# Two-bank maxima, a score ring that also carries the turned tiles, value bursts two steps back, and late steps of layer 1

### What does this kernel compute?

```python
# layer 0: 16 heads of 8
scores = einsum('bqhd,bkhd->bhqk', q * HEAD_DIM**-0.5, k)
out = einsum('bhqk,bkhd->bqhd', softmax(scores), v) @ Wo.T + bo
# layer 0 experts: silu(gate) * up, width 128, top 2 of softmax(t @ Wg.T + bg)
# layer 1 attention: heads normalised, scores between the 8 features of a head, over all 1024 rows
scores = einsum('bnsh,bnsk->bnhk', q, k / sqrt(S))
# layer 1 experts: gelu, width 512, top 2 of router
x = x + attn(xn) + experts(xn)
```

### Which lines change?

- Banks: 4 for blocks of the maxima, 3 for the score ring, 1 for the values. The separate bank for turned tiles is gone: turned maxima, turned outputs and ranks take their turns in the score ring, in a fixed order.
- One VectorE reduction reads two banks (two heads) and writes two maxima.
- Both value bursts (256 queries each) of a step are issued two steps later: one after the second head, one after the fourth. Before, the first half came one step later, the second two.
- ScalarE, not VectorE, copies the ranks of layer 0.
- The last batch's layer-1 steps from u = 17 run after the last batch's experts instead of beside those of the batch before.

```diff
-A_BANK, A_RING = 0, 3
-S_BANK, S_RING = 3, 3
-PV_BANK, AUX_BANK = 6, 7
+A_BANK, A_RING, A_READ = 0, 4, 2
+S_BANK, S_RING = 4, 3
+PV_BANK = 7
...
+def score_ring():
+    order = []
+    for y in range(B * Z):
+        for s in range(KT):
+            order += [("score", y * NB + s * GH + h) for h in range(GH)]
+            if s == 2 and y + 1 < B * Z:
+                order.append(("maxima", y + 1))
+            if s == 4 and y:
+                order.append(("out", y - 1))
+            if (y % Z, s) == (3, 7):
+                order.append(("ranks", y // Z))
+    order.append(("out", B * Z - 1))
+    return order
...
+        LATE = 17
+        def is_late(b, u):
+            return b == B - 1 and u >= LATE
...
# ScalarE
+            def copy_ranks(b):
+                act.wait_ge(ranks_ready[0], b + 1)
+                if b:
+                    act.wait_ge(rows_ready[0], b)
+                act.activation(ranks[:, :], psum[:, s_bank("ranks", b), 0:(NT + 1) * E], ACT.Copy).then_inc(ranks_copied[0], 1)
...
-                            if h == 1 and s == 3 and (z + 1 < Z or not last):
-                                copy_max(b, z + 1)
-                            if h == 2 and s == 5 and b * Z + z >= 1:
+                            if h == 3 and s == 2 and (z + 1 < Z or not last):
+                                copy_max(b * Z + z + 1, s_bank("maxima", b * Z + z + 1))
+                            if h == 3 and s == 4 and b * Z + z >= 1:
                                 stage_out(b * Z + z - 1)
+                            if (z, s, h) == (4, 0, 0):
+                                copy_ranks(b)
...
# TensorE
-                if before >= 0 or not turn_first:
-                    pe.wait_ge(amax_done, (b * Z + y) * NA + before + 1)
+                if j % A_READ == 0 and (before >= 0 or not turn_first):
+                    pe.wait_ge(amax_done, (b * Z + y) * (NA // A_READ) + before // A_READ + 1)
...
-                            if h == 1 and s == 2:
+                            if h == 1 and step >= 2:
                                 values(step - 2, 0)
-                            if h == 1 and step >= 2:
-                                values(step - 2, 1)
-                        if step and s != 1:
-                            values(step - 1, 0)
+                        if step >= 2:
+                            values(step - 2, 1)
...
             layer1(B - 1, True)
+            for u in range(LATE, TILES + 2):
+                layer1_step(B - 1, u)
...
# VectorE
-                dve.wait_ge(ascores, (b * Z + y) * NA + j + 1)
-                return dve.tensor_reduce(mpart[:, y % 2, kh, h, qt:qt + 1], psum[:, A_BANK + j % A_RING, :], AX.X, ALU.max).then_inc(amax_done, 1)
+                dve.wait_ge(ascores, (b * Z + y) * NA + j + A_READ)
+                bank = A_BANK + j % A_RING
+                dve.tensor_reduce(mpart[:, y % 2, kh, h:h + A_READ, qt], psum[:, bank:bank + A_READ, :], AX.X, ALU.max).then_inc(amax_done, 1)
```

More of the change, by code:

```diff
@@ L93, in ring_before, with s_bank @@
     return max(i for i in range(count) if i % ring == j) - count
+def score_ring():
[11 more added lines that the diff above has]
+    return order
+S_ORDER = score_ring()
+S_PLACE = {entry: i for i, entry in enumerate(S_ORDER)}
+def s_bank(kind, n):
+    return S_BANK + S_PLACE[kind, n] % S_RING
 def max_place(j):
@@ L319, in two_layers @@
         N_LATE, LATE_BANK = N_SETUP, A_BANK + A_RING
-        LATE_RING = AUX_BANK - LATE_BANK
+        LATE_RING = PV_BANK - LATE_BANK
         F_GROUPS, F_RING = 2 * NCH // 4, 6
@@ L749, in _, with copy_max @@
             batch(B - 1, True)
[L751 to L755, removed]
+            def copy_max(y, bank):
+                act.wait_ge(nm_turned, y + 1)
+                act.wait_ge(nm_stored[y % 2], y // 2 * 16 * NM_DMAS)
+                act.activation(nmT[:, y % 2, :], psum[0:SPLIT * GH * QT, bank, 0:P // 2].bitcast(BF16),
                                ACT.Copy).then_inc(nm_copied, 1)
@@ L759, in _ @@
                 if i == NA // 2 // GH:
-                    copy_max(0, 0)
+                    copy_max(0, PV_BANK)
                 act.wait_ge(wT_ready, 2 + i + 1)
@@ L779, in stage_out @@
                     act.wait_ge(norm_done, y)
-                o = psum[:, AUX_BANK, :].rearrange("p (n c) -> p n c", n=QT * GH)
+                o = psum[:, s_bank("out", y), :].rearrange("p (n c) -> p n c", n=QT * GH)
                 act.activation(o_st[:, y % O_RING, :].rearrange("p (n c) -> p n c", c=VW), o[:, :, 0:VW], ACT.Copy).then_inc(o_staged, 1)
+            def copy_ranks(b):
[3 more added lines that the diff above has]
+                act.activation(ranks[:, :], psum[:, s_bank("ranks", b), 0:(NT + 1) * E], ACT.Copy).then_inc(ranks_copied[0], 1)
             def attention(b, last):
@@ L792, in attention @@
                             act.wait_ge(scores, b * Z * NB + z * NB + n + 1)
-                            act.activation(probs[:, step % PSLOTS, h, :], psum[:, S_BANK + n % S_RING, :],
+                            act.activation(probs[:, step % PSLOTS, h, :], psum[:, s_bank("score", (b * Z + z) * NB + n), :],
                                            ACT.Exp).then_inc(exp_done, 1)
@@ L895, in layer1 @@
                     if not last:
-                        layer1_step(b + 1, u)
+                        if not is_late(b + 1, u):
+                            layer1_step(b + 1, u)
                         if u == TILES:
@@ L1012, in max_block, with turn_max, s_bank_read @@
                           ring[rows, g, 1, h % HH, kh * BANK:(kh + 1) * BANK], start=True, stop=True).then_inc(ascores, 1)
-            def turn_max(b, y):
-                pe.wait_ge(nm_ready, b * Z + y + 1)
-                pe.transpose(psum[:, AUX_BANK, 0:P // 2].bitcast(BF16), nm[:, y % 2, :], ident_bf[:, :]).then_inc(nm_turned, 1)
+            def turn_max(y, bank):
+                pe.wait_ge(nm_ready, y + 1)
+                pe.transpose(psum[:, bank, 0:P // 2].bitcast(BF16), nm[:, y % 2, :], ident_bf[:, :]).then_inc(nm_turned, 1)
+            def s_bank_read(kind, n):
+                i = S_PLACE[kind, n] - S_RING
+                if i < 0:
+                    return
+                kind, n = S_ORDER[i]
+                if kind == "score":
+                    pe.wait_ge(exp_done, n + 1)
+                elif kind == "maxima":
+                    pe.wait_ge(nm_copied, n + 1)
+                elif kind == "out":
+                    pe.wait_ge(o_staged, n + 1)
+                else:
+                    pe.wait_ge(ranks_copied[0], n * 3 + 1)
             pe.wait_ge(unit_loaded[0], 16 * UNIT_DMAS)
@@ L1025, in _ @@
                     if y and j == NA // 2:
-                        turn_max(0, 0)
+                        turn_max(0, PV_BANK)
             pe.wait_ge(wT_copied, 3 + N_LATE)
@@ L1046, in values, with turn_out @@
                     t.then_inc(pv_done, 1)
-            def turn_out(y, maxima):
+            def turn_out(y):
                 pe.wait_ge(o_copied, y + 1)
-                if y:
-                    pe.wait_ge(o_staged, y)
-                pe.wait_ge(nm_copied, maxima)
+                s_bank_read("out", y)
                 for k in range(QT):
-                    t = pe.transpose(psum[:, AUX_BANK, k * P:(k + 1) * P], oT[:, k * P:(k + 1) * P], ident[:, :])
+                    t = pe.transpose(psum[:, s_bank("out", y), k * P:(k + 1) * P], oT[:, k * P:(k + 1) * P], ident[:, :])
                 t.then_inc(o_turned, 1)
@@ L1070, in attention @@
                             n = s * GH + h
-                            before = ring_before(n, S_RING, NB)
-                            if (b * Z + z) * NB + before >= 0:
-                                pe.wait_ge(exp_done, (b * Z + z) * NB + before + 1)
+                            s_bank_read("score", (b * Z + z) * NB + n)
                             rows = slice(h // HH * HALF, h // HH * HALF + ROWS_USED)
-                            pe.matmul(psum[:, S_BANK + n % S_RING, :], ring[rows, g, 1, h % HH, s * P:(s + 1) * P],
+                            pe.matmul(psum[:, s_bank("score", (b * Z + z) * NB + n), :], ring[rows, g, 1, h % HH, s * P:(s + 1) * P],
                                       ring[rows, g, 0, h % HH, half * QH:(half + 1) * QH], start=True, stop=True).then_inc(scores, 1)
@@ L1079, in attention @@
                                 max_block(b, y, n, False)
-                            if h == 1 and s == 2:
+                            if h == 1 and step >= 2:
                                 values(step - 2, 0)
-                            if h == 1 and step >= 2:
-                                values(step - 2, 1)
-                        if step and s != 1:
-                            values(step - 1, 0)
-                        if (z, s) == (4, 2):
-                            pe.wait_ge(ranks_copied[0], b * 3 + 2)
+                        if step >= 2:
+                            values(step - 2, 1)
```

(45 more changed lines are left out.)

### What does the profiler show before the change?

How to read it: one execution, slowest core, us unless ns; L and a number is a source line. 1 busy time by engine, 2 the same in 40 slices (tenths; PEclk the granted TensorE clock), 3 DMA queues, 4 the chain that set the end, 5 groups by cost and what they waited for, 6 DMA issues and landing times.

```text
span 1260.0 us, 27237 instructions
## 1 busy us (share of the span) xinstructions
PE 1150.8 (91%) x9393; PEld 565.6 (45%) x9393; DVE 881.4 (70%) x1929; ACT 839.1 (67%) x1559; POOL 407.3 (32%) x880
## 2 busy tenths in 40 slices
PE   3789999999999999999999998899799999999990
PEld 2523222222232222222222225788677777777760
DVE  6778999999999999999999911365444343644021
ACT  2413888888888888888888895345556466564440
POOL 4431012522124221233211540222706637631404
PEclk9965999999999999999999999999999999999995
DMA  9431000100001010001100402443312223321312
GB/s 324 156 126 39 2 28 28 45 22 25 28 29 34 21 36 28 28 14 42 36 3 2 142 29 59 125 132 109 101 38 76 75 64 100 93 60 54 93 34 75
DMA packets 84860, 80.38 MB, mean 64 GB/s; under 512 B 10590, under 2 KB 70294, under 8 KB 84729
## 3 DMA queue, kind: packets, MB, share of 16 engines
q1 hardware_dynamic: 75004, 61.42, 16.2%
q0 software_dynamic: 8192, 16.79, 4.3%
q10 hardware_dynamic: 1536, 0.43, 0.2%
HBM read 42.53 MB, written 35.69 MB: 62 GB/s over the span
## 4 chain that ended last, share of the span: by engine, by line
PE 63%; DVE 22%; ACT 5%; issue 4%; POOL 3%; DMA 2%; SPq 1%; POOLq 0%; DVEq 0%; ACTq 0%
DVE mpart L1516 17%; PE psum L1042 15%; PE psum L1076 14%; PE psum L1230 5%; PE psum L1208 5%; PE psum L1011 4%; PE psum L1221 3%; PE psum L1127 3%; PE psum L1263 2%; POOL v_all L640 2%; PE psum L1055 1%; PE psum L1281 1%; PE psum L1211 1%; ACT probs L811 1%; PE psum L985 1%
## 5 line engine op out<-in xcount | busy, mean ns | idle before, releaser
L1516 DVE TENSOR_REDUCE mpart<-psum 128x1 f32<-128x512 f32 x1024 | 626.7, 683 | 18.5 <-PE psum L1011 17.1
L793 ACT ACTIVATE probs<-psum 128x512 f32<-128x512 f32 x1024 | 548.4, 597 | 86.3 <-PE psum L1076 81.8
L1011 PE MATMUL psum<-ring 51*128 51x512 bf16 x1024 | 352.5, 401 | 16.0 <-DVE mpart L1516 12.6
L1076 PE MATMUL psum<-ring 51*128 51x512 bf16 x1024 | 320.0, 386 | 0.4 <-ACT probs L793 0.2
L1042 PE MATMUL psum<-probs,v_all 128*9 128x256 f32 x4096 | 313.4, 384 | 0.4 <-ACT oT L773 0.4
L516 POOL TENSOR_TENSOR pool_pause<-ident 128x1 f32<-128x1 f32 x276 | 54.6, 198 | 531.3 <-DVE mx L1523 398.3
L811 ACT ACTIVATE probs<-psum 128x512 f32<-128x512 f32 x168 | 98.0, 595 | 130.8 <-PE psum L1221 81.9
L640 POOL DMA_INDIRECT v_all<-outs_dram,row_of x128 | 123.8, 967 | 157.1 <-DMA outs_dram<-probs 113.6
L1076 PEld LDWEIGHTS psum<-ring 51*128 51x128 bf16 x1024 | 68.5, 93 | 195.2 <-ACT probs L793 158.6
L1011 PEld LDWEIGHTS psum<-ring 51*128 51x128 bf16 x1024 | 85.7, 93 | 115.8 <-DVE mpart L1516 106.1
L1042 PEld LDWEIGHTS psum<-probs,v_all 128*9 128x9 f32 x4096 | 64.5, 88 | 154.2 <-issue 92.1
(11 more groups left out here) (232 smaller groups left out, 1052.3 us busy)
## 6 DMA issues: line engine op xcount, KB each, us to landing
probs<-rows_dram SPq DMA_DIRECT2D x48, 256.0 KB, 3.1
outs_dram<-probs SPq DMA_DIRECT2D x48, 256.0 KB, 2.4
rows_dram<-ring SPq DMA_DIRECT2D x12, 512.0 KB, 8.2
qk_parts_dram<-attn SPq DMA_DIRECT2D x8, 768.0 KB, 3.6
ring<-qk_parts_dram SPq DMA_DIRECT2D x64, 96.0 KB
ring<-qk_parts_dram SPq DMA_DIRECT2D x64, 64.0 KB
x_sb<-_attn_hidden_states_dram SPq DMA_DIRECT2D x4, 512.0 KB, 6.2
ring<-qk_parts_dram SPq DMA_DIRECT2D x64, 32.0 KB
```

The source lines that it names most:

```text
L793: act.activation(probs[:, step % PSLOTS, h, :], psum[:, S_BANK + n % S_RING, :], ACT.Exp).then_inc(exp_done, 1)
L1011: pe.matmul(psum[:, A_BANK + j % A_RING, :], ring[rows, g, 0, h % HH, q0:q0 + P], ring[rows, g, 1, h % HH, kh * BANK:(kh + 1) * BANK], sta ...
L1076: pe.matmul(psum[:, S_BANK + n % S_RING, :], ring[rows, g, 1, h % HH, s * P:(s + 1) * P], ring[rows, g, 0, h % HH, half * QH:(half + 1) * ...
L1516: return dve.tensor_reduce(mpart[:, y % 2, kh, h, qt:qt + 1], psum[:, A_BANK + j % A_RING, :], AX.X, ALU.max).then_inc(amax_done, 1)
```

### How fast was the old version?

| | before |
|---|---|
| median of 3 runs | 1262.15 us (1261.72 to 1264.1) |
| the profiled execution's own time | 1261.98 us |
| its span | 1260.0 us |
| PE (TensorE) busy | 1150.8 us, 91% |
| DVE (VectorE) busy | 881.4 us, 70% |
| ACT (ScalarE) busy | 839.1 us, 67% |
| POOL (GpSimd) busy | 407.3 us, 32% |
| mean granted TensorE clock | 0.958 |

### What was expected?

The prediction took VectorE's row maxima to bound attention, with TensorE and ScalarE close behind after the change. From 1262 us it took 24 (attention), 1 (opening maxima) and 8 (late steps), giving 1229 us, range 1214 to 1246.

### What happened to the run time?

Change in run time: -3.1%.

The changed kernel takes 1221.36 us (median of 4 runs, 1217.62 to 1222.53), the kernel before 1261.93 us in the same comparison. The ratio is 0.9687, with a 95% interval of 0.9664 to 0.971: faster by 3.1%. The forecast was 1229 us, range 1214 to 1246.

What follows compares the result with a forecast made beforehand.

Steps and rivals of the forecast that it cites:

- VectorE is the bound, and a pair costs 1.15 us instead of 1.22: Attention: VectorE limits; two-bank maxima save 0.075 us per pair, 36 us at most over 30 units, 24 us expected.
- what the idle time was: Attention: VectorE waits only 9.6 us of 400; narrow maxima take 0.61 us each back to back, period 0.638 us.
- Late steps: Last batch's layer-1 steps, moved behind its experts: save 8 us; their chain of some 17 us hides before the gathered rows.
- Moving the value bursts costs nothing: Attention: issuing the value bursts later changes no work and should cost nothing.
- The way to slower: Attention: VectorE stands 0.15 us before each of 480 wide maxima, 36 us more, 1290 us in all; slower given 0.05.
- The opening maxima: Maxima ahead of attention: wide maxima save 1 us there.

### Why was the prediction right, and where it wasn't?

The time was inside the range: 1221 us measured, 1229 forecast, and attention, the late steps and the opening each moved the way that was forecast. In the two traces the 30 units with maxima beside them gained 33.5 us, of which some 3 belong to a lower granted clock in the trace before (0.94 to 0.99 against 1.00); 24 were forecast. But the forecast gave that gain to the wrong part of the change. That the time fell inside the range was luck in that respect: it expected 25 us from the wide maxima, which brought about 7, and had no term for a fourth bank, which brought about 26. With 7 us from the wide maxima and the 6 to 7 measured for the late steps, its sum would have given about 1248 us, outside its range of 1214 to 1246.

(A unit is one of 32 pieces of the attention. In 30 of them TensorE writes, beside the scores, 32 blocks of which VectorE takes row maxima. A narrow maximum reads one block, in one bank of PSUM, a wide one two blocks in two banks.)

**The main cause is the fourth bank for the blocks of maxima, not the two-bank maxima.** With one-bank maxima, four banks and all the rest of the change the kernel takes 1227.8 us (0.9742 of before); with three banks instead of four 1252.8 us (0.9947). That one bank is worth 0.0205, or about 26 us. Reading two banks at once brings the last 0.0055, or 7 us (0.9742 to 0.9687); the two intervals together leave this one between about 1 and 13 us, but the steady units of the traces, which repeat to about 0.02 us, show it clearly: 19.97 us with three banks, 19.20 with four, 18.92 with wide maxima, 19.94 before. The traces add up to the same two sums. The fourth bank saves 20.9 us in the 30 units with maxima beside them (607.1 to 586.2 us) and 3.8 us in the opening, the wide maxima save 9.7 us in the 30 units (to 576.5 us) and cost 2.3 us in the opening. This split holds for the order in which the parts were added. Wide maxima in three banks can't be had, since a ring of pairs needs two pairs.

**Step "VectorE is the bound, and a pair costs 1.15 us instead of 1.22": the size was right, its worth was not.** The traces give 0.598 us for a narrow maximum and 1.131 us for a wide one, back to back. So the fixed part is 2 x 0.598 - 1.131 = 0.065 us per instruction (forecast 0.075), and 16 pairs could save 1.04 us per unit. They save 0.28 us, 19.20 to 18.92; the forecast expected two thirds of 1.2 us, 0.8, from this term alone. The other 0.76 us came back as waits for TensorE: 18.92 us less 16 x 1.131 and 0.08 for the small operation leave 0.74 us, most of it at the two places in a unit where TensorE turns tiles (drawn gaps of 0.23 and 0.32 us). TensorE and ScalarE stand close behind VectorE. With an eighth of each block left unread, VectorE does a pair in 1.00 us where it needn't wait, and the pairs still came every 1.089 us; in that kernel TensorE's groups for two heads (seven in 7.61 us, 1.087 us each) and ScalarE's exponentials (18 in 9.78 us, 0.54 us each) come at the same spacing. Which of these two holds the other there wasn't tried. The Trainium skill, "Perfetto Trace Analysis", section "Optimizing Scalar/DVE Operations", puts VectorE's overhead of one instruction at about 60 ns on SBUF and 125 ns on PSUM; these reductions read PSUM and show 65 ns, and the measurement decides. By the page's 125 ns a unit could have saved 16 x 0.125 = 2 us, an estimate.

**The step that failed: what the idle time was.** The forecast took 0.61 us as the time of a maximum back to back, from six in 3.67 us, and never asked why the period was 0.638 us. The six include the tail of the last one; their pitch, from start to start, is (3.67 - 0.68)/5 = 0.598 us. The period is 0.04 us longer than that pitch, 1.3 us per unit on average. Part of it is VectorE's own other work, which stays, and 0.74 us in a steady unit was starvation: with four banks that time is gone and VectorE stands without a gap. The waits were read as small (9.6 us in 400), since a row lasts 0.085 us longer than the pitch, and a wait shorter than that leaves no gap between two rows, while a longer one is drawn that much too short. In the steady unit before, two drawn gaps of 0.18 and 0.19 us are waits of 0.27 us each, and 0.17 us more are waits that aren't drawn: 0.71 of the 0.74 us. It showed in the pitch, 0.608 to 0.610 us where blocks were late, 0.598 where they weren't. The Trainium skill, "Perfetto Trace Analysis", section "Optimization Strategy", says that a gap which repeats on the engine that should be full can mean too little SBUF or PSUM for the next tile. That is what these runs show: gaps of 0.18 and 0.19 us in each unit with three banks, none with four.

How the bank works: TensorE issues in order, and in three places of a steady unit of the kernel before its next block of maxima comes later than a ring of three banks can cover. (1) Once a value burst and four transpositions stand between two blocks, 1.46 us from one to the next; VectorE loses 0.27 us. (2) Early in the unit two value bursts in a row, 1.30 us from block to block (264.91 to 266.21 us in the trace before), and then a burst and the turned maxima cost it 0.17 us (0.20 us with three banks and the bursts moved). (3) At the border of two units it loses 0.27 us, because 32 blocks don't divide by three banks and the ring starts anew: for its first two blocks a unit has two banks. A single value burst, as it stands there, costs nothing in the middle of the unit. TensorE's two-head stretch takes 1.087 us against VectorE's 1.196, so it catches up by only 0.11 us at a time. In a ring of four, which 32 does divide by, none of the three waits is left (19.25 us for 32 maxima, without a gap). So over a third of what the fourth bank gains per steady unit lies where the ring of three is numbered unevenly, and three banks numbered on from unit to unit might have had that part without a fourth; this wasn't tried.

**Late steps (the last batch's last steps of layer-1 attention, moved behind its experts): right.** Forecast 8 us; 7.0 us in the two traces (-6.8 up to the last group of tiles turned, -0.2 in the tail), and about 6 us (0.9734 against 0.9687; 1 to 11 by the intervals) when they were put back alone, where the experts' stretch grew back from 293.1 to 299.6 us. They do hide before the gathers: from the last expert copy to the end of the span it is 33.1 us before, 33.1 us without them and 32.9 us with them. In the changed kernel's timeline their last addition ends just before the first gathered rows are added:

```profile
1203.65 1.23 DVE L1732 TENSOR_TENSOR x_sb<-psum,x_sb 128x1024 f32<-128x1024 f32 x1 [4.79 <-PE psum L1175]
1204.91 0.17 DVE L1647 COPY wt_cur<-wt_all 128x16 f32<-128x16 f32 x1
1205.12 2.19 DVE L1654 SCALAR_TENSOR_TENSOR x_sb<-v_all,wt_cur,x_sb 128x128 f32<-128x128 f32 x8
...
1212.75 2.19 DVE L1654 SCALAR_TENSOR_TENSOR x_sb<-v_all,wt_cur,x_sb 128x128 f32<-128x128 f32 x8 [5.44 <-DMA v_all<-outs_dram,row_of]
```

The first addition of gathered rows has no wait for a gather: by the 11.3 us from the first gather to the first addition in the trace before, its rows had come at about 1202.7 us, so the late steps delay it by some 2.4 us. The second waits 5.44 us for its own, so that nothing is lost.

**Moving the value bursts costs nothing: right as far as it can be seen.** With the bursts put back alone the kernel takes 1218.2 us, ratio 0.9674 (0.9634 to 0.9714), against 0.9687. The traces show a small wait that the later bursts bring, of ScalarE's copy of the outputs for the last burst, 0.24 us per unit.

**The way to slower did not come.** It needed VectorE to stand 0.15 us before each wide maximum, because a pair of banks fills in one piece. It stands 9.6 us before 317 of them by the drawn gaps, 0.03 us each, and 0.05 us each with the hidden part (0.74 us for 16 in a steady unit). With two pairs of banks TensorE fills one while the other is read for 1.131 us, and filling takes one two-head stretch of 1.087 us.

**The opening maxima: the number was right, the cause was not.** From the first maximum to the end of unit 1 it is 42.9 us instead of 44.3, 1.4 us less (forecast 1 us, from the wide maxima). But with one-bank maxima in four banks it is 40.5 us, and in three banks 44.3 us. So the fourth bank saves 3.8 us here and the wide maxima cost 2.3 of them: VectorE stands before the pairs of unit 1 with drawn gaps of 0.24 to 0.78 us, where with one-bank maxima in four banks no gap is drawn. A likely reason, argued and not tested alone, is the one that the forecast gave for its way to slower: a pair has to wait until both its banks are full, and TensorE's transpositions (1.1 us for four) stand in between.

### What carries over to other kernels?

Before pricing a change to the busiest engine, compare its best pitch, in the longest run without a gap, with its average period, and explain the difference first: here more than half of the steady gain was starvation that stood in the trace as two short gaps and a pitch of 0.61 instead of 0.598 us. Where an in-order producer now and then does something longer than the ring holds, one more buffer can be worth more than a cheaper instruction; and look whether the ring's length divides the work of a round, for otherwise it is shorter at each border. And when three engines stand within a few per cent, a saving on the first is worth only the distance to the second.

### What did the runs show of the hardware that had not been expected?

- A maximum over two PSUM banks in one instruction runs at the rate of two separate ones, less one fixed part of 0.065 us: 1.131 us for 1,024 elements per partition against 0.598 us for 512. That is (1.131 - 0.598)/512 = 1.04 ns per element.
- The durations in the rows (683 and 1217 ns) are 0.085 us longer than these pitches in both cases, and in the kernel with one-bank maxima in four banks a row of the steady units lasts about 0.71 us at the same pitch of 0.598. So the mean ns of a row overstates what an instruction costs the engine; the count over a stretch without gaps gives it.
